# Rotary query halves: partner rows by DMA, the copy on ScalarE, both products on GpSimd

## The edit

ScalarE copies the projection of a batch from PSUM to m1. SyncE then starts two transfers that write every row of m1 to the neighbouring partition of m2. GpSimd multiplies m1 by the cosines and m2 by the sines and adds them. VectorE has no part in it any more; the semaphore `s_rot` counts one a batch instead of two.

```diff
--- before.py
+++ after.py
@@ -56,7 +56,6 @@
 BAR = -3.2e38
 MASKED = -1.0e30
 ROUNDS = TOPK // 8
-SWAP = [i ^ 1 for i in range(32)]
 NBUF = 4
 SRING = 6
 
@@ -257,6 +256,7 @@
             "s_s s_masked s_exp s_pt s_hi s_lo s_av s_rden s_on s_ott s_ot s_vo s_voc s_f s_last s_y").split())
 
         s_zero = sem("s_zero")
+        s_swap, s_cos = sem("s_swap"), sem("s_cos")
 
         block = ctx.enter_context(nc.Block())
 
@@ -343,6 +343,13 @@
             for b in LATE_BATCHES:
                 sp.wait_ge(s_wc, b - 1)
                 sp.dma_start(headw[b % 2], A["headw"][b]).then_inc(s_headw[b % 2], 16)
+            def partner_rows(b):
+
+                sp.wait_ge(s_rot, b + 1)
+                for a in range(2):
+                    sp.dma_start(m2[a::2, :], m1[1 - a::2, :]).then_inc(s_swap, 16)
+
+            partner_rows(0)
             for b in LATE_BATCHES:
                 sp.wait_ge(s_pe, b - 1)
                 sp.dma_start(pairw[:, b % 2], A["pairw"][b]).then_inc(s_pairw[b % 2], 16)
@@ -353,9 +360,12 @@
             sp.wait_ge(s_wc, NB)
             for p in range(9, 12):
                 vo_weights(p)
+            partner_rows(1)
             for p in range(12, NPAIR):
                 sp.wait_ge(s_vo, VOW_FREE[p] + 1)
                 vo_weights(p)
+            for b in LATE_BATCHES:
+                partner_rows(b)
             for k in range(2):
                 sp.wait_ge(s_y, k + 1)
                 sp.dma_start(A["out"][:, k * 256:(k + 1) * 256], yout[:, k * 256:(k + 1) * 256]).then_inc(s_out, 16)
@@ -403,9 +413,11 @@
 
             def rotate(b):
 
-                m2v = m2[:, :].rearrange("p (h n) -> p h n", h=BP)
-                pool.wait_ge(s_rot, 2 * b + 2)
+                m1v, m2v = (m[:, :].rearrange("p (h n) -> p h n", h=BP) for m in (m1, m2))
+                pool.wait_ge(s_swap, 32 * (b + 1))
+                G.tensor_tensor(m1v, m1v, ropeC[:, :].unsqueeze(1).broadcast_to([P, BP, P]), ALU.mult).then_inc(s_cos, 1)
                 link(G.tensor_tensor(m2v, m2v, ropeS[:, :].unsqueeze(1).broadcast_to([P, BP, P]), ALU.mult))
+                pool.wait_ge(s_cos, b + 1)
                 G.tensor_tensor(m1[:, :], m1[:, :], m2[:, :], ALU.add).then_inc(s_rope, 1)
                 pool.wait_ge(s_rope, b + 1)
 
@@ -564,6 +576,14 @@
                     copy(Qv[0][pp, g, :, hs, :].rearrange("p b h r -> p h b r"),
                          full[pp, :].rearrange("p (h b r) -> p h b r", h=BP, b=NQ)).then_inc(s_ch if part == 0 else s_ph, 1)
 
+            def whole_rope_queries(b):
+                act.wait_ge(s_pe, b + 1)
+                if b:
+                    act.wait_ge(s_pl, 2 * b)
+                else:
+                    act.wait_ge(s_krope, 1)
+                copy(m1[:, :], ps[:, PB[b], :]).then_inc(s_rot, 1)
+
             def latent_queries(b):
                 act.wait_ge(s_c, b + 1)
                 if b:
@@ -591,6 +611,7 @@
 
             products(0)
             products(1)
+            whole_rope_queries(0)
             act.wait_ge(s_kms, 1)
             nc.scalar.activation(small[:, 224:232], small[:, 216:224], ACT.Sqrt).then_inc(s_krt, 1)
             latent_queries(0)
@@ -610,6 +631,7 @@
             whole_and_high_keys(1)
             latent_queries(1)
             whole_and_high_keys(2)
+            whole_rope_queries(1)
             act.wait_ge(s_ffn, 1)
             copy(zbuf, ps[:, FFNB, :]).then_inc(s_zc, 1)
             whole_and_high_keys(3)
@@ -634,6 +656,8 @@
             for w in PLAN:
                 if w == ("t", 0):
                     exp(0)
+                if w[0] == "pe":
+                    whole_rope_queries(w[1])
                 if w[0] == "c":
                     latent_queries(w[1])
                 if w[0] == "ph":
@@ -826,18 +850,6 @@
             dve.sem_inc(s_index, 1)
 
 
-            def rotate(b):
-
-                pe = ps[:, PB[b], :]
-                dve.wait_ge(s_pe, b + 1)
-                if b:
-                    dve.wait_ge(s_pl, 2 * b)
-                else:
-                    dve.wait_ge(s_krope, 1)
-                V.stream_shuffle(m2[:, :], pe, SWAP).then_inc(s_rot, 1)
-                V.tensor_tensor(m1[:, :].rearrange("p (h n) -> p h n", h=BP), pe.rearrange("p (h n) -> p h n", h=BP),
-                                ropeC[:, :].unsqueeze(1).broadcast_to([P, BP, P]), ALU.mult).then_inc(s_rot, 1)
-
             for k in range(ROUNDS):
                 V.max(top8[:, :], acc[:, :]).then_inc(s_top, 1)
                 dve.wait_ge(s_top, 2 * k + 1)
@@ -849,8 +861,6 @@
                 if k == 4:
                     dve.wait_ge(s_krt, 1)
                     V.reciprocal(small[:, 232:240], small[:, 224:232]).then_inc(s_krec, 1)
-                if k in (5, 9):
-                    rotate((k - 5) // 4)
                 dve.wait_ge(s_top, 2 * k + 2)
 
 
@@ -884,9 +894,7 @@
                 if w[0] in RING:
                     bank = TBANK[use % len(TBANK)]
                     use += 1
-                if w[0] == "pe":
-                    rotate(w[1])
-                elif w[0] == "s":
+                if w[0] == "s":
                     masked(w[1])
                 elif w[0] == "t":
                     n = w[1]
@@ -1052,7 +1060,7 @@
                 if b == 1:
                     pe.wait_ge(s_cf, 1)
                 elif b:
-                    pe.wait_ge(s_rot, 2 * b + 2)
+                    pe.wait_ge(s_rot, b + 1)
                 project(CB[b], Wc[:, b % 2]).then_inc(s_c, 1)
 
             def vo_products(p, bank):
@@ -1070,7 +1078,7 @@
                     elif VOB[p] == FFNB:
                         pe.wait_ge(s_zc, 1)
                     else:
-                        pe.wait_ge(s_rot, 4 if p else 2)
+                        pe.wait_ge(s_rot, 2 if p else 1)
                     vo_products(p, VOB[p])
 
             products(0)
@@ -1106,7 +1114,7 @@
             pe.wait_ge(s_ktf, 4)
             pe.wait_ge(s_zc, 1)
             pe.wait_ge(s_cf, 2)
-            pe.wait_ge(s_rot, 4)
+            pe.wait_ge(s_rot, 2)
 
             def ring_free(use):
```

## What the kernel has to compute

```python
q = (rmsnorm(x @ q_a_w) @ q_b_w)             # 1024 rows, 32 heads, 128 + 64 columns
q_nope, q_pe = q[..., :128], q[..., 128:]
q_pe = rope_interleaved(q_pe, pos)           # pairs (x0, x1): x0*cos - x1*sin, x1*cos + x0*sin
scores = (q_nope @ k_nope + q_pe @ rope(k_pe)) * 192 ** -0.5
idx_scores = sum_n iw_n * relu(iq_n @ ik)    # 16 indexer heads; top 128 keys of a row are kept
out = softmax(where(topk & causal, scores, -inf)) @ v @ o_w
x = x + out * silu(lora_ffn(x))
```

## Baseline

| what | value |
|---|---|
| median of 3 runs | 213.1 us (211.57 to 213.53) |
| profiled execution | 214.08 us |
| its span on the slowest core (3) | 212.3 us |
| spans of the eight cores | 206.2 to 212.3 us |
| busy PE / DVE / ACT / POOL | 86% / 73% / 62% / 23% |
| chain that ended last, by engine | PE 58%, ACT 16%, DMA 8%, issue 8%, DVE 7% |
| a rotation on VectorE: shuffle, multiplication | 738 ns, 672 ns (medians of 4) |
| GpSimd 128 x 512 float32, one operation | 1276 ns |
| selection ends (mask written) | 109.68 us |

### One profiled run, no edit

One profiled execution on the slowest core, in us unless ns is written; L12 is line 12 of the kernel. 1 busy time (PEld: TensorE's weight loads), 2 busy tenths in 40 slices (PEclk: granted clock), 3 DMA queues, 4 the chain that ended last, 5 costly groups with the idle time before them and its releaser, 6 DMA issues.

```text
span 212.3 us, 4100 instructions; the slowest of 8 cores (206.2 to 212.3 us)
## 1 busy us (share of the span) xinstructions
PE 182.5 (86%) x1461; PEld 139.9 (66%) x1461; DVE 155.9 (73%) x365; ACT 130.7 (62%) x286; POOL 49.3 (23%) x54
## 2 busy tenths in 40 slices
PE   0277899999999999889777979988998999989874
PEld 0145459988899999523146867966786777767552
DVE  2685556249999999999966537668899687768643
ACT  2137522248891777898846797897575766666410
POOL 8000000000000814998913346280000000000000
PEclk9999999999999999999979999999999999999979
DMA  6996998979970299450940000000000000000001
GB/s 171 205 331 175 342 363 305 316 249 304 293 281 15 65 308 311 129 230 14 268 166 2 0 3 2 0 3 0 3 2 3 0 3 2 0 3 0 5 0 49
DMA packets 6964, 26.11 MB, mean 123 GB/s; under 512 B 1184, under 2 KB 1824, under 8 KB 5792
## 3 DMA queue, kind: packets, MB, share of 16 engines
q1 hardware_dynamic: 6944, 25.84, 38.1%
HBM read 25.58 MB, written 0.26 MB: 122 GB/s over the span
## 4 chain that ended last, share of the span: by engine, by line
PE 58%; ACT 16%; DMA 8%; issue 8%; DVE 7%; SPq 1%; ACTq 0%
PE ps L929 51%; PE ps L1170 6%; DMA wearly<-in_wown 5%; ACT treg L629 4%; DMA spare<-in_vow 4%; ACT treg L469 4%; DVE treg L895 2%; ACT pairw L469 2%; DVE Sm L870 2%; ACT Qh L469 2%; ACT treg L585 1%; DVE wearly L903 1%; DVE On L879 1%; ACT cf L469 1%; ACT xreg L469 1%
## 5 line engine op out<-in xcount | busy, mean ns | idle before, releaser
L469 ACT ACTIVATE treg<-ps 128x384 f16<-128x384 f32 (+4 forms) x56 | 26.1, 504 | 20.1 <-PE ps L1170 19.4
L870 DVE CUSTOM_DVE_ANT_0 Sm<-ps,xreg 128x128 f32<-128x128 f32 (+7 forms) x32 | 24.2, 755 | 14.0 <-ACT xreg L469 10.1
L895 DVE TENSOR_TENSOR treg<-ps,treg 128x384 f16<-128x384 f32 (+3 forms) x48 | 25.1, 551 | 8.5 <-ACT treg L469 8.4
L629 ACT ACTIVATE treg<-Sm,nmax 128x128 f32<-128x128 f32 (+7 forms) x32 | 24.8, 775 | 3.7 <-DVE nmax L870 3.5
L1170 PE MATMUL ps<-ident,treg 128*128 128x128 f32 x144 | 22.0, 280 | 3.6 <-ACT treg L629 3.2
L929 PE MATMUL ps<-KTh,Qh 128*128 128x512 f32 (+3 forms) x48 | 20.8, 434 | 0.2 <-ACT ireg L590 0.2
L929 PE MATMUL ps<-ireg,pairw 128*128 128x512 f32 (+1 forms) x40 | 18.0, 569 | 2.8 <-ACT pairw L469 1.8
L842 DVE MAX8 top<-acc 128x8 f32<-128x1024 f32 x16 | 19.6, 1226 | 0.5
L844 DVE MATCH_REPLACE8 acc<-top,acc 128x1024 f32<-128x1024 f32 x16 | 19.3, 1209 | 0.0
L929 PE MATMUL ps<-Vhl,treg 128*128 128x64 f16 x432 | 18.0, 193 | 0.9 <-DVE On L879 0.8
L929 PEld LDWEIGHTS ps<-Vhl,treg 128*128 128x128 f16 x432 | 14.8, 98 | 5.7 <-issue 2.7
(11 more groups left out here) (172 smaller groups left out, 361.9 us busy)
## 6 DMA issues: line engine op xcount, KB each, us to landing
ireg<-in_iqw SPq DMA_DIRECT2D x4, 1024.0 KB, 17.8
hreg<-in_headw SPq DMA_DIRECT2D x4, 1024.0 KB, 11.0
spare<-in_vow SPq DMA_DIRECT2D x6, 576.0 KB, 11.6
ireg<-in_vow SPq DMA_DIRECT2D x5, 576.0 KB, 13.1
xreg<-in_x SPq DMA_DIRECT2D x4, 512.0 KB, 9.4
pairw<-in_pairw SPq DMA_DIRECT2D x4, 512.0 KB, 11.0
hreg<-in_vow SPq DMA_DIRECT2D x3, 576.0 KB, 6.8
xreg<-in_vow SPq DMA_DIRECT2D x2, 576.0 KB, 6.7
```

The lines of the kernel that those rows point to most:

```text
L469: return nc.scalar.activation(out, in_, ACT.Copy)
L629: nc.scalar.activation(Pr[i % 2][:, 0:n], Sm2[i % 2][:, 0:n], ACT.Exp, bias=nmax[:, i:i + 1], scale=-1.0, accum_out=den[:, i:i + 1]).then_ ...
L870: V.tensor_tensor_reduce(Sm2[i % 2][:, 0:n], src, mrep[:, mask_at(b):mask_at(b) + n], -SCALE, 3.0e38, ALU.add, ALU.min, nmax[:, i:i + 1]). ...
L895: V.tensor_tensor(PTl[:, n % NBUF, 0:nb * P], ps[:, bank, 0:nb * P], PTh[:, n % NBUF, 0:nb * P], ALU.subtract).then_inc(s_lo, 1)
```

## Expected

TensorE was taken to bound most of the kernel, with ScalarE setting the order where the change acts. The sum 1.3 + 1.3 + 0.5 - 0.6 = 2.5 us slower gave 215.6 us, range 212.9 to 218.2.

## On the chip

The edit cost 2.6% of the run time.

The changed kernel took 218.67 us (median of four runs, 217.71 to 219.3), against 213.04 us before, a ratio of 1.0264 with a 95% interval of 1.0208 to 1.032: 5.6 us slower.

A forecast was written before the change was run, and what follows sets the result against it.

The forecast's parts named there:

- attention starts 1.3 us later: Start of attention: ScalarE's gate copy delayed 0.7 us by batch 0's late copy and 0.6 by batch 1's copy.
- the late rotation: Batch 0 before attention: GpSimd's sum at 87.8 instead of 86.4, so ScalarE's copy of 87.10 starts 0.7 us late.
- GpSimd's first addition: GpSimd's sum for batch 0, forecast at 87.8 us instead of 86.4, starting ScalarE's copy of 87.10 0.7 us late.
- The exponential behind the copy: In attention, ScalarE's copy of batch 2 precedes the first exponential, which begins some 1.5 us later, 1.3 on the chain.
- Batch 3 and VectorE's relief: In attention: batch 3 costs perhaps 0.5 us, and less work on VectorE gives back about 0.6 us.
- No gain from the selection: VectorE's removed work in the selection brings nothing: mask ready at 109.68, TensorE busy with scores until about 111.9.
- The transfers: The first transfer should land before GpSimd needs it at 83.81 us, or be late by well under 1 us.

The follow-up runs named there:

- the kernel with both costs taken out: The changed kernel, with ScalarE copying batch 2 behind the first exponential and VectorE multiplying batches 0 and 1 by the cosines: 214.12 us, ratio to before 1.0067.

## Afterwards

### Why the prediction was right or wrong

The change made the kernel 5.6 us slower (ratio 1.0264). The forecast was 2.5 us slower, 215.6 us, with an upper bound of 218.2. The direction and two places of the loss were right; the size was wrong, by one term of the sum and by one thing left out of it. Distances below are from the first MAX8 of the selection on the same core; OT holds the attention's output, and the first copy into it comes some 30 us behind the first transpose.

**The main cause** is extra work in two engines' strict order, where each was waited for last ahead of or in the first steps of the attention. GpSimd has one more 1.28 us multiplication for batch 0 and for batch 1, in a row that pauses once, for 0.28 us, from 82 us on, and the first score matmul waits for the row's last operation. That operation ended at 44.7 us instead of 42.0, and the first score came 2.7 us later: 2.5 are the two multiplications (1.23 us from one start to the next), 0.2 the last two Ql, which took 2.84 us instead of 2.61. ScalarE's copy of batch 2 waits for TensorE's projection ahead of the first exponential: 1.1 us. Together 3.8 us on a core at full clock. With GpSimd's additional multiplications alone, the first score came 2.2 us late and the kernel took 214.5 and 215.5 us. With the early multiplications by the cosines given to VectorE and the copy put behind the exponential, transfers and copies kept, the kernel took 214.1 us, and 4.2 to 4.5 of the 5.6 us were gone: 2.5 by these distances, the rest with the clock of TensorE (below).

**The step that failed:** "attention starts 1.3 us later". The prediction followed ScalarE (0.7 for the late rotation, 0.6 for a copy) to the gate's copy, which came 1.3 later as said (29.3 to 30.6 us after the first MAX8). From there it went on through the weights, and that path did come later by about as much: TensorE's last matmul on them began at 42.4 us instead of 40.9 on core 0. But GpSimd's own row goes to the first score too, by the wait for the last Ql. It gained two multiplications, not one, and the start moved by 2.7 us. The prediction counted GpSimd's first addition only for what it does to ScalarE. On the slowest core before, core 3, GpSimd's row was hidden by the 2.45 us wait for weights:

```profile
104.44 2.60 POOL L399 TENSOR_TENSOR Ql<-m,Qh 64x512 fp32r<-64x512 f32 x2
```

```profile
107.31 1.08 PE L929 MATMUL ps<-spare 128*64 128x512 f32 x4 [2.45 <-DMA spare<-in_vow]
```

Even there the row ended at 107.04, only 1.3 us ahead of the first score at 108.32, less than the 2.5 us that it gained. Another core of the same profile showed it openly; TensorE on core 0 before:

```profile
104.17 1.08 PE L929 MATMUL ps<-spare 128*64 128x512 f32 x4 [1.27 <-ACT ireg L590]
105.60 0.30 PE L929 MATMUL ps<-KTh,Qh 128*128 128x128 f32 x1 [0.35 <-POOL Ql L399]
```

That [0.35 <-POOL Ql] says that any time added to GpSimd there is added to the start.

The Trainium skill ("GPSIMD Engine Reference", section 4.1 Engine selection) advises VectorE for elementwise work on a tile and puts GpSimd at about half its speed for two inputs. The traces agree: 1.276 us against VectorE's 0.672 for a product of the same size. The engine that received the work was the slower one, and it had no gap at that place, for all that it was busy 23% of the span.

**The exponential behind the copy:** 1.3 us forecast, 1.1 measured. With the two swapped in the changed kernel 1.3 came back at the first transpose, 0.9 of it still there at the first copy into OT. Right. ScalarE's timeline at the place, core 1 after the change:

```profile
116.77 0.60 ACT L481 ACTIVATE m<-ps 128x512 f32<-128x512 f32 x1 [2.00 <-PE ps L937]
117.27 0.39 ACT L651 ACTIVATE treg<-Sm,nmax 128x128 f32<-128x128 f32 x1
```

**Batch 3 and VectorE's relief:** a cost of 0.5 and a return of 0.6 were forecast. Their sum is 0.1 us gained, and measured was nothing: 3.8 us late at the first transpose, 3.8 at the first copy into OT. Neither was measured alone, so that they cancel may be luck in both sizes.

**No gain from the selection:** right. Its end moved from 44.6 to 43.6 us, but the first mask matmul, which needs it, from 44.3 to 46.9, behind the later scores. The reason was only half right. On the slowest core TensorE was busy with scores 2 us beyond the mask, as the prediction says, but on core 0, at full clock, the mask was just in time (its last part ready at 107.86, the first mask matmul beginning at 107.58). An earlier mask could have won something there only with scores that came earlier too.

**The transfers:** the first was forecast as late by well under 1 us at worst. Right: GpSimd began on it at 83.39 us (core 1) without a wait. The tempting wrong reading is of the later ones. GpSimd sat idle for 11.3 us until they landed, but a VectorE shuffle in their place moved the start by 0.2 us and the first copy into OT by 0.1. The Trainium skill ("DMA: Bandwidth & Descriptors", section Anatomy of one DMA — SWDGE (gpsimd) path) gives a transfer on GpSimd's path a fixed cost of about 2 us whatever its size. These were issued by SyncE, 128 KB each, and landed 1.9 us after issue at the least, 2.1 in the median and 5.3 at most; the median is near that figure.

**What was left out:** TensorE's clock. At full clock the kernel is 3.3 us slower by the median spans (207.4 to 210.7 us), on the slowest core of a run 5.9 (211.0 to 216.9). The difference is cores with a mean clock of 0.976, 9 of 32 after the change and none of 160 before, each run's slowest core among them. What the change adds is at the start of the attention. In the last 8 us ahead of the first score TensorE was idle for 1.4 to 2.6 us in two profiles of the kernel before and for 2.8 to 3.1 after. On the slowest core after, the clock then was 0.62 and 0.53 for two stretches of 4 us. From the first score to the first copy into OT it needed 38.5 us, against 35.5 at full clock; before, the slowest core needed 36.1 against 34.5.

GpSimd's multiplications are enough for this, as far as one profile can show it: with both products on GpSimd and nothing else changed, TensorE was idle for 2.9 to 3.3 us ahead of the first score, and on three of eight cores the mean clock from 104 to 122 us was 0.81 and the stretch to OT took 36.8 us instead of 34.2 to 34.4. The kernel before had no core under 0.91 from 104 to 122 us, 16 cores in two profiles. Low clocks there are not new in themselves: in the second of these profiles five of eight cores came late to the mask matmuls. That the idle time is what makes the clock fall deeper is argued, not shown. A second low stretch, near the end of the kernel, stands in profiles before and after; the core with 0.976 in the profile has both. Why some cores have the second and others not stays open, and how much of the 5.6 us is the clock's alone is an estimate: the 5.6 less the 3.8 of the distances, about 2.

### What to carry to other kernels

Before work is given to an engine with a low busy share, look for the stretch in which it would run and ask who waits for that engine's last instruction there, on several cores and not only the slowest, where another wait may hide it. An in-order engine should not be given a copy that waits for TensorE ahead of an exponential that is ready. And a long idle time "until the transfer landed" is only a cost if the engine is not idle again behind it, waiting for something later.

### What was not expected

VectorE's three instructions that write the mask took longer while GpSimd was at work. Core 1 after the change, GpSimd in its Ql of batch 1 at the time, which took 2.84 us for two instead of 2.61:

```profile
105.81 0.75 DVE L867 TENSOR_SCALAR maskb<-acc 128x512 bf16<-128x512 f32 x1
106.59 1.14 DVE L868 COPY maskb<-cmask 16x128 bf16<-16x128 bf16 x1
107.66 0.41 DVE L869 TENSOR_SCALAR maskb<-acc 128x512 bf16<-128x512 f32 x1
```

The same three on core 0 before, with GpSimd idle:

```profile
106.88 0.43 DVE L857 TENSOR_SCALAR maskb<-acc 128x512 bf16<-128x512 f32 x1
107.34 0.18 DVE L858 COPY maskb<-cmask 16x128 bf16<-16x128 bf16 x1
107.45 0.41 DVE L859 TENSOR_SCALAR maskb<-acc 128x512 bf16<-128x512 f32 x1
```

A copy of 16 x 128 took 1.14 us instead of 0.18. So VectorE reached the mask 2.3 us earlier than before (41.3 instead of 43.6 us after the first MAX8), and only 1.0 of that was left at its end. The same was seen where VectorE multiplied m1 in place beside GpSimd, in the kernel with both costs taken out: 1.44 and 1.57 us, where the same product in place took 0.67 with GpSimd idle (in the kernel with only the ScalarE copy added). MAX8 beside GpSimd stayed at 1.23 us. The Trainium skill ("SBUF — State Buffer", section SBUF: two separate sides) describes a pair of ports into the on-chip memory that the two engines share as an exclusive lock, held for a whole instruction; VectorE takes it in a two-port mode or with two inputs from that memory. These durations fit that, as each excess is below one GpSimd operation of 1.28 to 1.43 us; no run here tests the lock by itself.
